# Sums of both directions moved to the stage of weight products, logit weights made inside the first factors, supports made inside the spread

**Trace summary.** The page is one execution under the profiler, slowest core; times in us unless marked ns, Lnnn a source line. Parts: engine busy times, 40 slices in busy tenths (PEclk is TensorE's granted clock), DMA queues, the critical chain, the costliest instruction groups (busy, mean ns, idle before and its releaser), DMA issues. The chain is left out here.

```text
span 2757.2 us, 34115 instructions
## 1 busy us (share of the span) xinstructions
PE 1909.8 (69%) x12112; PEld 1160.4 (42%) x12112; DVE 1741.7 (63%) x4047; ACT 1144.5 (42%) x1410; POOL 120.6 (4%) x138
## 2 busy tenths in 40 slices
PE   2968888883736789988499874381907270399948
PEld 1648887882313334444244353240505130144423
DVE  4558999884647688861211179999999936721151
ACT  1558898973542235443222152553617130310040
POOL 0000000000000121110000010000000003000000
PEclk9989999995977899999799987695958685699959
DMA  5610101103114100000421212010100006000001
GB/s 183 251 47 24 27 23 34 31 12 119 31 62 172 39 24 24 20 22 18 142 72 66 69 18 45 4 24 0 20 6 16 10 12 256 16 0 1 0 0 61
DMA packets 90493, 137.98 MB, mean 50 GB/s; under 512 B 28664, under 2 KB 58232, under 8 KB 86648
## 3 DMA queue, kind: packets, MB, share of 16 engines
q1 hardware_dynamic: 78688, 122.26, 13.1%
q0 software_dynamic: 7232, 12.59, 2.2%
q10 hardware_dynamic: 4448, 1.57, 0.3%
HBM read 85.41 MB, written 50.99 MB: 49 GB/s over the span
## 5 line engine op out<-in xcount | busy, mean ns | idle before, releaser
L575 PE MATMUL acc<-VB,A 128*128 x2048 | 376.9, 254 | 75.3 <-DVE off L542 73.3
L575 PE MATMUL acc<-VB,off 128*128 x2048 | 375.2, 255 | 0.0
L450 ACT ACTIVATE step<-A,d_step 128x1024 bf16<-128x1024 f32 x256 | 274.9, 1141 | 36.8 <-DVE A L540 35.8
L1268 PE MATMUL xo_ps_s<-xs,yT_hi_s 128*128 128x512 f16 x1024 | 234.2, 388 | 19.0 <-ACT xo_s L1354 12.6
L575 PEld LDWEIGHTS acc<-VB,A 128*128 128x128 bf16 x2048 | 207.1, 101 | 92.3 <-issue 54.0
L1260 PE MATMUL ytr_s<-id_s,y_hi_s 128*128 128x128 f16 x512 | 40.5, 242 | 284.5 <-ACT y_hi_s L1338 284.5
L575 PEld LDWEIGHTS acc<-VB,off 128*128 128x128 bf16 x2048 | 203.5, 99 | 2.9
L1566 DVE SCALAR_TENSOR_TENSOR work_s<-AT,mid_i_s 128x2048 f16<-128x2048 f32 x84 | 192.9, 2346 | 0.0
L1098 PE MATMUL o_ps_l<-n_x,M 128*128 128x512 f16 x512 | 113.6, 386 | 105.7 <-ACTq L1104 105.7
L540 DVE TENSOR_TENSOR A<-step,AT 128x2048 bf16<-128x2048 bf16 x128 | 156.0, 1219 | 31.4 <-ACT step L450 31.4
L1268 PEld LDWEIGHTS xo_ps_s<-xs,yT_hi_s 128*128 128x128 f16 x1024 | 100.9, 100 | 142.9 <-ACT xo_s L1354 15.4
(11 more groups left out here) (384 smaller groups left out, 3573.3 us busy)
## 6 DMA issues: line engine op xcount, KB each, us to landing
adj_rows<-in_adj SPq DMA_DIRECT2D x16, 1024.0 KB, 5.4
adj<-adj_rows SPq DMA_DIRECT2D x16, 512.0 KB, 2.9
A<-s_rows SPq DMA_DIRECT2D x8, 1024.0 KB, 7.0
sym_rows<-adj SPq DMA_DIRECT2D x16, 512.0 KB, 4.5
enc<-num SPq DMA_DIRECT2D x16, 260.0 KB, 4.5
enc_in<-enc SPq DMA_DIRECT2D x16, 260.0 KB, 2.7
A<-in_x SPq DMA_DIRECT2D x1, 4096.0 KB, 16.2
xs<-in_x SPq DMA_DIRECT2D x1, 4096.0 KB, 16.8
```

What stands on the lines that cost most here:

```text
L450: nc.scalar.activation(step[:, k % 2, e, :], s_bc[:, b, half * HALF:(half + 1) * HALF], ACT.Sigmoid, bias=keep["d_step"][:, bass.ds(h * NT ...
L575: return nc.tensor.matmul(acc[j][:, g, :], (on, off)[g][:, (2 * i + k) % SLOTS, e, bass.ts(j, P)], VB[:, h % 2, 4 * i + 2 * k + e, g].rear ...
L1268: nc.tensor.matmul(o_ps[:], yT_hi[:, t % 2, k, :], x[:, k, :], start=(k == 0 and s == 0), stop=False)
```

**Old kernel.**

| what | value |
|---|---|
| time, median of 3 runs | 2758.75 us (2755.28 to 2761.65) |
| the profiled execution | 2759.07 us, its span 2757.2 us |
| TensorE matmul (PE) busy | 1909.8 us, 69% |
| VectorE (DVE) busy | 1741.7 us, 63% |
| ScalarE (ACT) busy | 1144.5 us, 42% |
| GpSimd (POOL) busy | 120.6 us, 4% |
| DMA | 137.98 MB, mean 50 GB/s |
| granted TensorE clock, mean | 0.853 of full speed |

**Task.**

```python
# layer 2, in each of two steps (S = adj, R = row-normalised S + I)
logits = (Xa @ W1) @ W2 @ (Xa @ W3).T      # the factors: Q W2 and K
A  = softmax(keep_top_p(softmax(logits)))  # "sharpen"
Xf = R @ Xf; Xa = A @ Xa
Z  = Z + Xf @ U1[s] + Xa @ U2[s]           # the weight products
# layer 3: both directions are summed
adj2 = (A + A.T) * 0.5 + I; deg = adj2.sum(1)
y = 1e-8 * (deg**-0.5)[:, None] * adj2 * (deg**-0.5)[None, :] @ x   # as rows scaled, spread, scaled
# layer 4
x4 = act_quant(relu(layernorm(x)))         # 4 bits
support = act_quant(relu(x4 @ weight_q))   # 4 bits
out = adj @ support                        # scaled back
```

**Change tried.**

`first_factors` loses the sums and makes the logit weights itself, between its first turn and its first products. `reproject` takes the sums, with loads and stores of them in GpSimd's queue, and orders its first loads. `spread_support` replaces the spread of layer 3 and the stage of supports: PE turns and multiplies a pair of tiles between the spreads of the next pair. The removed lines of functions that are shown above are left out here.

```diff
-def first_factors(nc, sem, dims, keep, x_hi, x_lo, qk, adj, A8, M, to, sums, dinv, dinv_half):
 ...
+def first_factors(nc, sem, dims, ins, keep, x_hi, x_lo, qk, w_qk, to):
 ...
+            sp.dma_start(w1[:], W1.rearrange("(c p) a -> p c a", p=P)).then_inc(lw_in, 16)
+            sp.dma_start(w2[:], W2).then_inc(lw_in, 16)
+            for k in range(2):
+                sp.dma_start(Wk[:, :, k * A:(k + 1) * A], W3.rearrange("(c p) a -> p c a", p=P)).then_inc(lw_in, 16)
+            sp.wait_ge(lw_in, 64)
+            sp.wait_ge(lw_out, 2)
+            sp.dma_start(to, w_qk).then_inc(lw_kept, 16)
+            sp.wait_ge(lw_kept, 16)
 ...
             join(0)
+            dve.wait_ge(lw_tr, 1)
+            nc.vector.tensor_copy(w1T[:], w1T_ps[:]).then_inc(lw_ev, 1)
+            dve.wait_ge(lw_mm, 1)
+            for k in range(2):
+                nc.vector.tensor_copy(Wq[:, :, k * A:(k + 1) * A], wq_ps[:]).then_inc(lw_out, 1)
             for i in range(NCH):
                 if i + 1 < NCH:
                     join(i + 1)
+                low_parts(i)
 ...
+            def turn(i):
 ...
+            def factors(i):
 ...
+            turn(0)
             pe.wait_ge(lw_in, 64)
             for c in range(DT):
+                last = nc.tensor.transpose(w1T_ps[:, c, :], w1[:, c, :], ident[:])
             last.then_inc(lw_tr, 1)
             pe.wait_ge(lw_ev, 1)
             for c in range(DT):
+                last = nc.tensor.matmul(wq_ps[:, c, :], w1T[:, c, :], w2[:], start=True, stop=True)
             last.then_inc(lw_mm, 1)
+            pe.wait_ge(lw_out, 2)
+            factors(0)
+            with pe.Fori(1, NCH) as i:
+                turn(i)
+                factors(i)
 ...
+    sym_at = [1 + (t in (4, 8)) for t in range(NT - 2)] + [0, 0]
 ...
-            sp.dma_start(wqk32, w_qk).then_inc(qk_in, 16)
             load(0)
+            sp.wait_ge(w_in[0], 16)
             load(1)
 ...
+            pool.dma_start(wqk32, w_qk).then_inc(qk_in, 16)
 ...
             for i, U in enumerate(weights):
+                if i == 0:
+                    pool.wait_ge(rows_in[0], 64)
                 if i >= 2:
                     pool.wait_ge(w_low, i - 1)
                 pool.dma_start(w32[:, i % 2].rearrange("p (c n) -> p c n", c=DT), U.rearrange("(c p) n -> p c n", p=P)).then_inc(w_in[i], 16)
 ...
+            def sym_load(t):
+                pool.dma_start(sym_rows[:, t % 2], adj.rearrange("(t p) m -> t p m", p=P)[t]).then_inc(sym_in[t % 2], 16)
+
+            pool.wait_ge(w_low, NW)
+            sym_load(0)
+            sym_load(1)
+            for t in range(NT):
+                pool.wait_ge(doubled, t + 1)
+                pool.dma_start(to[:, t, :], M[:, t % 2]).then_inc(sym_out[t % 2], 16)
+                if t + 2 < NT:
+                    sym_load(t + 2)
+            for b in range(2):
+                pool.wait_ge(sym_out[b], 8 * NT)
 ...
+                if t == NT - 2:
+                    act.wait_ge(half_deg, 1)
+                    nc.scalar.activation(root[:], sums[:], ACT.Sqrt).then_inc(rooted, 1)
 ...
+            def symmetric(t):
+                b = t % 2
+                dve.wait_ge(sym_in[b], 16 * (t // 2) + 16)
+                if t >= 2:
+                    dve.wait_ge(sym_out[b], 16 * (t // 2))
+                nc.vector.scalar_tensor_tensor(out=M[:, b], in0=sym_rows[:, b], scalar=1.0, in1=A8[:, t, :], op0=ALU.mult,
+                                               op1=ALU.add, accum_out=sums[:, t:t + 1], saturate=False).then_inc(added, 1)
+                dve.wait_ge(added, t + 1)
+                diagonal = M[:, b, bass.ts(t, P)]
+                nc.vector.scalar_tensor_tensor(out=diagonal, in0=keep["ident16"][:], scalar=2.0, in1=diagonal, op0=ALU.mult,
+                                               op1=ALU.add, saturate=False).then_inc(doubled, 1)
+
+            def row_scales_of_sums():
+                own = Steps(dve, sym_own)
+                nc.vector.tensor_scalar(sums[:], sums[:], 0.5, 1.0, ALU.mult, ALU.add).then_inc(half_deg, 1)
+                dve.wait_ge(rooted, 1)
 ...
+                for n in range(sum(sym_at[:t]), sum(sym_at[:t + 1])):
+                    symmetric(n)
+                if t == NT - 2:
+                    row_scales_of_sums()
 ...
-def quantized_support(nc, sem, dims, keep, xs, wq, cols, out_q):
+def spread_support(nc, sem, dims, keep, A_T, parts, xs, scale, wq, cols, out_q):
 ...
+    DT, CH = D // P, 2
+    NCH = NT // CH
 ...
+        o_ps, tr_ps, s_ps = [m.ps(f"q_o{i}", [P, D]) for i in range(2)], [m.ps(f"q_tr{i}", [P, DT, P], BF16) for i in range(2)], [
+            m.ps(f"q_s{i}", [P, D]) for i in range(2)]
 ...
+        @block.tensor
+        def _(pe):
+            def spread(t):
+                if t >= 2:
+                    pe.wait_ge(added, t - 1)
+                for k in range(NT):
+                    for s, part in enumerate(parts):
+                        last = nc.tensor.matmul(o_ps[t % 2][:], A_T(k, t), part[:, k, :], start=(k == 0 and s == 0),
+                                                stop=(k == NT - 1 and s == len(parts) - 1))
+                last.then_inc(mm, 1)
+            def turn(t):
+                pe.wait_ge(hq_ready, t + 1)
+                if t >= 2:
+                    pe.wait_ge(hT_ev, t - 1)
+                for c in range(DT):
+                    last = nc.tensor.transpose(tr_ps[t % 2][:, c, :], hq[:, t % (2 * CH), bass.ts(c, P)], keep["ident16"][:])
+                last.then_inc(hq_tr, 1)
+            def product(t):
+                pe.wait_ge(hT_ev, t + 1)
+                if t >= 2:
+                    pe.wait_ge(s_ev, t - 1)
+                for c in range(DT):
+                    last = nc.tensor.matmul(s_ps[t % 2][:], hT[:, t % 2, c, :], wq[:, c, :], start=(c == 0), stop=(c == DT - 1))
+                last.then_inc(s_mm, 1)
+            for c in range(NCH + 1):
+                for j in range(CH):
+                    if c < NCH:
+                        spread(CH * c + j)
+                    if c:
+                        for t in tiles(c - 1):
+                            (product if j else turn)(t)
         @block.scalar
         def _(act):
+            def levels(c):
+                act.wait_ge(var_ready, c + 1)
+                nc.scalar.activation(group(rstd, c), group(var, c), ACT.Sqrt).then_inc(rooted, 1)
+                act.wait_ge(scaled, c + 1)
+                for t in tiles(c):
+                    if t >= 2 * CH:
+                        act.wait_ge(hq_ready, t - 2 * CH + 1)
+                    nc.scalar.activation(h[:, t % (2 * CH)], xs[:, t, :], ACT.Relu, bias=nmr[:, t:t + 1],
+                                         scale=rstd[:, t:t + 1]).then_inc(h_ready, 1)
+            def turned(t):
+                act.wait_ge(hq_tr, t + 1)
+                if t >= 2:
+                    act.wait_ge(s_mm, t - 1)
+                nc.scalar.activation(hT[:, t % 2], tr_ps[t % 2][:], ACT.Copy).then_inc(hT_ev, 1)
+            def supports(t):
+                act.wait_ge(s_mm, t + 1)
+                if t >= 2:
+                    act.wait_ge(sq_ready, t - 1)
+                nc.scalar.activation(s32[:, t % 2], s_ps[t % 2][:], ACT.Relu, scale=cols[:, 1:2]).then_inc(s_ev, 1)
+            for c in range(NCH + 1):
+                if c:
+                    for t in tiles(c - 1):
+                        turned(t)
+                    for t in tiles(c - 1):
+                        supports(t)
+                if c < NCH:
+                    levels(c)
         @block.vector
         def _(dve):
+            own = Steps(dve, own_sem)
+            v = nc.vector
+            def do(ins):
+                own.did(ins)
+                own.settle()
+            def add(t):
+                dve.wait_ge(mm, t + 1)
+                v.scalar_tensor_tensor(out=xs[:, t, :], in0=o_ps[t % 2][:], scalar=scale, in1=xs[:, t, :], op0=ALU.mult,
+                                       op1=ALU.add).then_inc(added, 1)
+                dve.wait_ge(added, t + 1)
+                do(v.bn_stats(stats[:, t, :], xs[:, t, :]))
+                do(v.bn_aggr(mv[:, t, :], stats[:, t, :]))
+            def scales(c):
+                r, n, of = group(rstd, c), group(nmr, c), group(var, c)
+                dve.wait_ge(rooted, c + 1)
+                do(v.reciprocal(r, r))
+                do(v.tensor_tensor(n, r, r, ALU.mult))
+                do(v.tensor_tensor(n, n, of, ALU.mult))
+                do(v.tensor_scalar(n, n, -0.5, 1.5, ALU.mult, ALU.add))
+                do(v.tensor_tensor(r, r, n, ALU.mult))
+                v.scalar_tensor_tensor(out=n, in0=group(mv, c)[:, :, 0], scalar=-1.0, in1=r, op0=ALU.mult,
+                                       op1=ALU.mult).then_inc(scaled, 1)
+            def quantise(t):
+                a = h[:, t % (2 * CH)]
                 dve.wait_ge(h_ready, t + 1)
+                v.tensor_scalar(a, a, cols[:, 0:1], ACT_LEVELS, ALU.mult, ALU.min).then_inc(h_cut, 1)
```

(224 more changed lines are left out.)

**Forecast.** VectorE's sums were taken to bound the first factors, and the merged spread to be the largest term. 27 + 6 + 45 = 78 us less gave 2681 us, range 2666 to 2701 for 8 in 10.

**Effect.** Run time went down by 3.3%.

The kernel after takes 2667.34 us (median of 4 runs, 2666.23 to 2671.17). Against the kernel before, run beside it (2759.2 us), the ratio is 0.9671, 95% interval 0.9654 to 0.9688: about 92 us less by the medians.

A forecast was written before the change was run, and what follows sets the result against it.

The forecast's parts named there:

- The merged spread: Layer 3's spread merged with the supports: 80 us behind the spread shrink to 21 plus a 14 us tail, 45 us less.
- The first factors: First-factor stage without VectorE's sums: PE and ScalarE set four tiles at 10 to 12 us, ending 27 us earlier.
- The sums in the weight products: Stage of weight products: one or two sums (2.55 or 5.1 us) fit VectorE's idle 7.81 us a tile, charged nothing.
- strongest way to a slower kernel: Sums waiting for loads and stores hold PE up 5.5 us in sixteen tiles: 88 us lost, 2769 us; slower: 0.03.
- The order of the first loads: Start of the weight products: loading rows alone first starts PE's transposes about 8 us earlier, of which 6 are counted.

**Why the prediction was right, and where its terms were off.**

**The main cause.** The gain of 92 us (2759.2 to 2667.34 us) comes first of all from the merged stage of layer 3's spread and the supports. With that part alone in the kernel before, the kernel took 2706.37 us, 49.7 us less than the 2756.05 beside it, and the stretch from the spread to the last spread fell from 190.5 to 140.06 us. With everything changed but turns and products of the tiles put behind the whole spread, that stretch was 179.8 us: 39.7 of the 50.4 us are the place of the products, 10.7 the statistics under the spread and a barrier less (12.8 by two other profiles of the old stages, which took 192.6 us). Behind the spread a tile took 3.85 us. Of it PE worked 2.31 (products 1.68 to the start of the next transposes, transposes 0.63, at a granted clock of 0.50) and waited 1.54 for ScalarE's copy between turning (the transposes) and multiplying. In the merged stage fourteen tiles add 15.05 us to the spread (127.40 against 112.35 us for a spread without them), 1.08 each. So of the 2.77 us saved a tile, 1.54 are the wait, which the next spread now covers, and 1.23 are PE's own work, mostly its clock; this split is worked out from the rows, as no run changed the wait and the clock apart.

**The merged spread, forecast at 45 us: right in kind, 5.4 too small.** The forecast said that four products and four transposes would add 1.5 us to each of fourteen tiles, 21 us, and the last two leave a tail of 14. The tiles added 1.08 us each, 15.05 in all, because the transposes too ran at the higher level, eight of them in 0.45 us. The tail was 12.65 us, the barrier in it. Together 27.7 and not 35. The spread itself took 1.7 us of that back (112.35 us and not 110.68): the granted clock in its first 6.6 us was 0.74, and 1.00 in the profile before. The new form isn't the reason, as the old spread took 112.37 us too in the kernels with the sums alone and with the logit weights alone. Against their 192.6 us the merged stage saves 52.5.

**The first factors, forecast at 27 us: 29.8 measured.** The forecast said that VectorE's sixteen sums (41 us) bound this stage and that without them PE and ScalarE would set four tiles at 10 to 12 us; it was 10.6. The sums moved alone saved 22.9 us in this stage, the logit weights merged alone 9.5; that both together saved 29.8 and not 32.4 shows nothing, as the same stage took 52.57 us and not 54.58 in the kernel with the products behind the spread. The term was 2.8 us short. Up to VectorE's last operation, to which the forecast counted, 27.7 us were saved; the rest is that the next stage now starts 1.5 us after it and not 3.7 as before, when SyncE waited 3.6 us at the stage's end for the last store of sums.

**The sums in the weight products, forecast as free: right.** VectorE had 7.81 us idle in most tiles there. With the sums moved alone, loads in the old order, that stage took 252.5 us against 252.9 before, and VectorE's wait fell to 5.27 us, or to 2.5 to 2.7 where two sums lie in one tile. The forecast's strongest way to a slower kernel, that sums held up PE 5.5 us in each tile, did not come.

**The order of the first loads, forecast at 6 us: 3.9 in one profile, 7.2 in another.** PE's first transposes came 11.58 us after the stage's start and not 18.82, 7.2 us earlier, and the first tile's last products were still 6.5 us ahead. The stage as a whole gained 3.9 (253.29 to 249.35). PE's first wait for a later load of rows was 4.98 us and not 3.08, but the one after it 3.09 and not 4.19, so these waits took back 0.8 of the 2.6 that were lost again; the rest is not broken down here. The first wait was 4.75 us with the logit weights merged alone, where no sums lie in the stage, so the sums need not be its reason; what set it stays open. In the kernel with the products behind the spread the code of this stage is the same, yet it took 246.09 us, 7.2 less than before:

```profile
1284.97:1531.06 246.09, 215.99 (x1152) 106.01 (x1152) 90.28 (x120) 59.45 (x79) 22.01 (x42) 0.94 0.42 140
```

Its first tile, from its products to those of the next, took 15.67 us at a granted clock of 0.96, and 20.80 at 0.75 in the kernel after. The forecast 6 lies between the two profiles. No run changed the load order by itself; that it brings the gain is inferred from the sums moved alone, which changed this stage's time by 0.4 us.

**What the sum left out.** 50.4 + 29.8 + 3.9 = 84.1 of the profile's 91.2 us lie in changed stages. The other 7.1 lie in stages whose code is the same: 3.6 ahead of the first change, 1.9 in the first sharpening, 1.7 from the second sharpening to the spread, less 0.1 in the last spread. Such stretches differ between runs of unlike kernels: in six profiles the first one ended between 821.1 and 829.5 us. Added up, the unchanged stages took 2222.0 us in the kernel after, the least of the six, and 2229.1 in the kernel before, the most; in the kernel with the products behind the spread it was 2227.7. So nothing shows that the change brought these 7.1 us. Against the eight later runs of the kernel before (2756.05 us) the kernel after gains 88.7 us; the three parts alone gained 49.7, 20.4 and 7.9 beside the same runs, 78.0 together, and what is left is the load order, never run alone, and such scatter.

Of the 13.2 us between the forecast 78 and the 91.2, the unchanged stages are the largest piece (7.1 + 5.4 + 2.8 - 2.1). The measured 2667.34 us is 13.7 below the forecast 2681 and only 1.3 us inside the lower end of its range, 2666: the main cause was as forecast, but that the range held by so little was luck, as the 7.1 us that no term stood for nearly carried the time out of it.

**What to carry to other kernels.**

A stage of short steps in a chain (turn on PE, copy on ScalarE, multiply on PE) pays for every wait; laid between long independent matmuls of the stage ahead, a tile cost 1.08 us of PE time instead of 3.85 us. Vector work that bounds one stage is worth moving to a stage in which the timeline shows that engine idle for longer than the work in every turn (2.55 us into 7.8). Merging a stage only for its barrier, its loads or its statistics brought less (9.5 us with the logit weights, 10.7 to 12.8 with the statistics). Stages of the same code differed here between profiles by 2.0 us (first factors), 3.3 (weight products) and 8.4 (all up to the end of the split), so a term of that size is not explained from one pair of profiles.

**What the runs showed of the hardware.**

The clock of TensorE followed how the same products were placed. Behind the spread, with PE waiting 1.5 us for a copy in every tile, the granted clock was 0.50 for 63 us, the 1.2 GHz level: four products of 512 columns took 1.68 us from their start to that of the transposes behind them, 0.42 each. Between the spreads the granted clock was 0.99, the 2.4 GHz level. The Trainium skill, "TensorE: Matmul & The Clock Gate", section "Wait — 56ns, not 53.3ns?", gives 426.7 and 215.7 ns from start to start at 512 columns for the two levels; the trace agrees (0.42, and 1.73 us from the start of eight products to the next spread, 0.216 each). In the tail of the kernel after, behind PE's wait of 4.75 us and the last transposes, eight products took 3.60 us and not 1.89 (granted clock 0.73 in that stretch), so the last pair paid for the lower level again.
